# Queries of three attentions from raw rows and centred weights, with the norm's rate multiplied in afterwards

## The edit

A centred copy of each query weight (centring matrix times Wq) is made on TensorE and kept in SBUF: that of l0x ahead of the loop, those of l2x and l3x in each turn behind the output projection of l0x. The queries are products of this copy with the raw rows xs, issued right behind the variance products, and land in lin(u), where the centred rows were. VectorE multiplies them by the rate, for l0x and l2x in one operation ahead of the one with the bias, for l3x in the same operation as the constant. The normed rows and their write to SBUF are gone. Two unread products stand behind each of these norms instead of four, and the third pair of scores of slot 0 waits for the rate of slot 1.

```diff
--- before.py
+++ after.py
@@ -189,6 +189,7 @@
         peak = sb("peak", [128, 2, 4, 4])
         minus = sb("minus", [128, 4], BF16)
         value_bias = sb("value_bias", [128, 128])
+        centred_q = {tag: sb("centred_q_" + tag, [128, 128]) for tag in ("l0x", "l2x", "l3x")}
         bkm, bqm, part_scaled = (sb(name, [128, 4]) for name in ("bkm", "bqm", "part_scaled"))
         crest = sb("crest", [128, SLOTS, 4, 4, 4])
         beyond, beforeb, onesb = (sb(name, [128, 128], BF16) for name in ("beyond", "beforeb", "onesb"))
@@ -662,6 +663,11 @@
                 for u in U:
                     pe.wait_ge(*SCALAR[tag, "sq", u])
                     pe.matmul(aux(u), K["mean"], sq[:, u, :], start=True, stop=True).then_inc(*TENSOR.did(tag, "v", u))
+                if tag in centred_q:
+                    if tag == "l2x":
+                        pe.wait_ge(*SCALAR["centred q", "l3x"])
+                    for u in U:
+                        pe.matmul(lin(u), centred_q[tag][:], src(u), start=True, stop=True).then_inc(*TENSOR.did(tag + " q", u))
                 if tag in ("l0x", "l2x", "l3x", "l1c"):
                     pe.wait_ge(*VECTOR["a2" if tag == "l1c" else tag, "kv", 0])
                 unread(scb(0), behind)
@@ -688,6 +694,8 @@
                     if a == 0:
                         pe.wait_ge(*VECTOR[tag, "kv", u])
                         pe.wait_ge(*VECTOR[tag, "q", u])
+                    if u == 0 and a == 2 and dh == 8:
+                        pe.wait_ge(*SCALAR[tag, "rs", 1])
                     for b in (0, 1):
                         c = 2 * hf + b
                         at = slice(32 * c, 32 * c + 32)
@@ -1167,18 +1175,22 @@
             pe.wait_ge(*SCALAR["ctx sq"])
             pe.matmul(aux(1)[0:64, 0:NC], K["mean64"][0:64, :], sq[0:64, 0, 0:NC], start=True, stop=True)\
                 .then_inc(*TENSOR.did("ctx v"))
+            pe.wait_ge(loaded["l0"], 16)
+            pe.matmul(scb(1)[:, 0:128], K["centre"], W["l0"]["Wq"], start=True, stop=True).then_inc(*TENSOR.did("centred q", "l0x"))
             end_turn(pe, TENSOR, 1)
-            pe.wait_ge(loaded["l0"], 16)
 
             with pe.Fori(0, TURNS) as t:
 
                 unread(lin(0), 4)
                 pe.wait_ge(*VECTOR["begin", 1])
                 context_kv("l0x", W["l0"]["Wk"], W["l0"]["Wv"], cs, 8)
-                norm("l0x", lambda u: xs[:, u, :], lambda u: VECTOR["begin", u], 4)
-                linear("l0x q", W["l0"]["Wq"], lambda u: xn[:, u, :], lambda u: [VECTOR["l0x", "n", u]])
+                norm("l0x", lambda u: xs[:, u, :], lambda u: VECTOR["begin", u], 2)
                 cross("l0x", 8)
                 linear("l0x y", W["l0"]["Wo"], lambda u: xn[:, u, :], lambda u: [VECTOR["l0x", "o", u]])
+                for n, g in enumerate(("l2", "l3")):
+                    pe.wait_ge(loaded[g], 16)
+                    pe.matmul(scb(1)[:, 128 * n:128 * n + 128], K["centre"], W[g]["Wq"], start=True, stop=True)\
+                        .then_inc(*TENSOR.did("centred q", g + "x"))
 
                 for u in U:
                     pe.wait_ge(*VECTOR["l0x res", u])
@@ -1384,8 +1396,7 @@
                 pe.wait_ge(loaded["l2"], 16)
                 unread(scb(0), 6)
                 context_kv("l2x", w["Wk"], w["Wv"], cs, 8)
-                norm("l2x", lambda u: xs[:, u, :], lambda u: VECTOR["l1f res", u], 4)
-                linear("l2x q", w["Wq"], lambda u: xn[:, u, :], lambda u: [VECTOR["l2x", "n", u]])
+                norm("l2x", lambda u: xs[:, u, :], lambda u: VECTOR["l1f res", u], 2)
                 for u in U:
                     pe.wait_ge(*VECTOR["l2x q", u])
                     pe.wait_ge(*VECTOR["l2x", "kv", 1])
@@ -1470,8 +1481,7 @@
                 w = W["l3"]
                 pe.wait_ge(loaded["l3"], 16)
                 context_kv("l3x", w["Wk"], w["Wv"], cs, 8)
-                norm("l3x", lambda u: xs[:, u, :], lambda u: VECTOR["l2f res", u], 4)
-                linear("l3x q", w["Wq"], lambda u: xn[:, u, :], lambda u: [VECTOR["l3x", "n", u]])
+                norm("l3x", lambda u: xs[:, u, :], lambda u: VECTOR["l2f res", u], 2)
                 cross("l3x", 8)
                 linear("l3x y", w["Wo"], lambda u: xn[:, u, :], lambda u: [VECTOR["l3x", "o", u]])
                 unread(scb(3), 6)
@@ -1846,6 +1856,8 @@
             A(rs[0:64, 0, 0:NC], aux(1)[0:64, 0:NC], ACT.Ln, bias=eps[0:64, :]).then_inc(*SCALAR.did())
             act.wait_ge(*SCALAR.last())
             A(rs[0:64, 0, 0:NC], rs[0:64, 0, 0:NC], ACT.Exp, scale=-0.5).then_inc(*SCALAR.did("ctx rs"))
+            act.wait_ge(*TENSOR["centred q", "l0x"])
+            A(centred_q["l0x"][:], scb(1)[:, 0:128], ACT.Identity).then_inc(*SCALAR.did("centred q", "l0x"))
             end_turn(act, SCALAR, 1)
             act.wait_ge(loaded["l3"], 16)
             A(gate[:], W["l3"]["gates"], ACT.Tanh).then_inc(gated, 1)
@@ -1854,6 +1866,9 @@
                 exp_set()
                 norm("l0x")
                 cross("l0x", 8)
+                act.wait_ge(*TENSOR["centred q", "l3x"])
+                for n, tag in enumerate(("l2x", "l3x")):
+                    A(centred_q[tag][:], scb(1)[:, 128 * n:128 * n + 128], ACT.Identity).then_inc(*SCALAR.did("centred q", tag))
                 token_rstd("l0f a")
                 act.wait_ge(*VECTOR["l0f a", "offset"])
                 for i in range(4):
@@ -2046,6 +2061,12 @@
                     v.tensor_tensor(dst(u), lin(u), rs[:, u, :], ALU.mult).then_inc(*VECTOR.did(tag, "n", u))
                     then(u)
 
+            def scaled(tag, u):
+
+                v.wait_ge(*TENSOR[tag + " q", u])
+                v.wait_ge(*SCALAR[tag, "rs", u])
+                chain(v.tensor_tensor(xn[:, u, :], lin(u), rs[:, u, :], ALU.mult))
+
             def affine(name, u, dst, src, g, b):
                 v.wait_ge(*VECTOR.last())
                 v.tensor_scalar(dst[:, u, :], src[:, u, :], g, b, ALU.mult, ALU.add).then_inc(*VECTOR.did(name, u))
@@ -2386,10 +2407,9 @@
                         .then_inc(*VECTOR.did("begin", u))
 
                 context_kv("l0x", W["l0"]["bk"], 8)
-                norm("l0x", lambda u: xn[:, u, :])
-                for u in U:
-                    v.wait_ge(*TENSOR["l0x q", u])
-                    v.tensor_scalar(qT[:, u, 0, :], lin(u), W["l0"]["bq"], 8 ** -0.5, ALU.add, ALU.mult)\
+                for u in U:
+                    scaled("l0x", u)
+                    v.tensor_scalar(qT[:, u, 0, :], xn[:, u, :], W["l0"]["bq"], 8 ** -0.5, ALU.add, ALU.mult)\
                         .then_inc(*VECTOR.did("l0x", "q", u))
                 cross("l0x", 8)
                 v.wait_ge(gated, 1)
@@ -2580,10 +2600,9 @@
                 w = W["l2"]
                 v.wait_ge(loaded["l2"], 16)
                 context_kv("l2x", w["bk"], 8)
-                norm("l2x", lambda u: xn[:, u, :])
-                for u in U:
-                    v.wait_ge(*TENSOR["l2x q", u])
-                    v.tensor_scalar(qT[:, u, 0, :], lin(u), w["bq"], None, ALU.add).then_inc(*VECTOR.did("l2x q", u))
+                for u in U:
+                    scaled("l2x", u)
+                    v.tensor_scalar(qT[:, u, 0, :], xn[:, u, :], w["bq"], None, ALU.add).then_inc(*VECTOR.did("l2x q", u))
                 for u in U:
                     v.wait_ge(*TENSOR["l2x S", u])
                     softmax_sub(scb(u)[:, 0:4 * KC].rearrange("p (j k) -> p j k", j=4), pX(u)[:, 0], sm(u, 0, 4), 2)\
@@ -2641,10 +2660,10 @@
                     residual("l2f res", u, aux(u), 6)
 
                 context_kv("l3x", 0.0, 8)
-                norm("l3x", lambda u: xn[:, u, :])
                 for u in U:
                     v.wait_ge(*TENSOR["l3x q", u])
-                    v.tensor_scalar(qT[:, u, 0, :], lin(u), 8 ** -0.5, None, ALU.mult)\
+                    v.wait_ge(*SCALAR["l3x", "rs", u])
+                    v.scalar_tensor_tensor(qT[:, u, 0, :], lin(u), 8 ** -0.5, rs[:, u, :], ALU.mult, ALU.mult)\
                         .then_inc(*VECTOR.did("l3x", "q", u))
                 cross("l3x", 8)
                 for u in U:
```

## What the kernel has to compute

```python
def _layernorm(x, axis=-1, eps=1e-05):
    m = jnp.mean(x, axis=axis, keepdims=True)
    v = jnp.var(x, axis=axis, keepdims=True)
    return (x - m) / jnp.sqrt(v + eps)

# reference():
x = x + tanh(g_xattn[0]) * _L0_xattn_ref(_layernorm(x), ctx, ctx, Wq, bq, Wk, bk, Wv, bv, Wo, bo)   # 16 heads of 8
...
x = x + tanh(g_xattn[2]) * _L2_xattn_ref(_layernorm(x), ctx, ctx, Wq, bq, Wk, bk, Wv, bv)           # one head of 128
...
x = x + tanh(g_xattn[3]) * _L3_xattn_ref(_layernorm(x), ctx, Wq, Wkv, Wo)                           # 16 heads of 8, no bias
```

## The kernel as it stood

| what | value |
|---|---|
| median of three runs | 1670.46 us |
| the profiled execution's own time | 1676.56 us |
| its span in the profile | 1674.8 us |
| mean granted clock of TensorE | 0.97 |
| busy: PE, DVE, ACT, POOL | 1505.6, 857.0, 753.2, 150.1 us |
| chain that ended last, by engine | PE 78%, DVE 11%, ACT 6%, issue 2% |

### Profiler output for the unedited kernel

How to read it: one execution, slowest core, us unless ns; L and a number is a source line. 1 busy time by engine, 2 the same in 40 slices (tenths; PEclk the granted TensorE clock), 3 DMA queues, 4 the chain that set the end, 5 groups by cost and what they waited for, 6 DMA issues and landing times.

```text
span 1674.8 us, 22216 instructions
## 1 busy us (share of the span) xinstructions
PE 1505.6 (90%) x8890; PEld 672.2 (40%) x8928; DVE 857.0 (51%) x1670; ACT 753.2 (45%) x1325; POOL 150.1 (9%) x209
## 2 busy tenths in 40 slices
PE   5869999999999989988799999999999999888296
PEld 2333323343444447523233333434444357333294
DVE  3385677452665552434756883634664442464212
ACT  2554556436454244244555556255453253442043
POOL 0000111100022000000001112000111000020331
PEclk9999999999999999999999999999999899999598
DMA  5000000000000100000000000000001000030341
GB/s 208 1 1 1 1 2 1 1 0 1 1 1 1 51 1 1 1 2 1 1 1 1 1 1 1 0 1 0 1 1 51 1 0 1 1 88 1 102 130 63
DMA packets 18106, 30.29 MB, mean 18 GB/s; under 512 B 4640, under 2 KB 12640, under 8 KB 17104
## 3 DMA queue, kind: packets, MB, share of 16 engines
q1 hardware_dynamic: 16752, 26.23, 4.9%
q0 software_dynamic: 1248, 2.59, 0.5%
HBM read 23.62 MB, written 5.19 MB: 17 GB/s over the span
## 4 chain that ended last, share of the span: by engine, by line
PE 78%; DVE 11%; ACT 6%; issue 2%; DMA 1%; POOL 1%; PEldq 0%; SPq 0%; POOLq 0%; ACTq 0%; PEld 0%; DVEq 0%
PE ps L848 8%; PE ps L957 5%; PE ps L722 4%; PE ps L894 4%; PE ps L1449 3%; PE ps L1435 3%; PE ps L760 3%; PE ps L1090 3%; PE ps L1010 2%; PE ps L907 2%; PE ps L661 2%; PE ps L988 2%; PE ps L699 2%; PE ps L695 2%; PE ps L1347 2%
## 5 line engine op out<-in xcount | busy, mean ns | idle before, releaser
L2152 DVE TENSOR_REDUCE peak<-ps 128x1 f32<-128x512 f32 x256 | 163.1, 683 | 84.1 <-PE ps L848 84.0
L1764 ACT ACTIVATE big<-ps 128x512 f32<-128x512 f32 x256 | 138.3, 596 | 108.6 <-PE ps L886 107.9
L1787 ACT ACTIVATE big<-ps 128x512 f32<-128x512 f32 (+3 forms) x256 | 101.2, 436 | 101.4 <-PE ps L988 100.4
L877 PE MATMUL ps<-qT,pp 32*128 32x512 f32 x512 | 144.4, 639 | 0.0
L848 PE MATMUL ps<-pp,qT 32*128 32x512 f32 x512 | 142.9, 639 | 1.4 <-ACT pp L1887 1.4
L2197 DVE TENSOR_REDUCE crest<-ps 128x2 f32<-128x512 f32 (+3 forms) x128 | 105.4, 825 | 56.2 <-PE ps L963 55.9
L988 PE MATMUL ps<-qT,pp 32*128 32x128 f32 (+3 forms) x512 | 123.1, 479 | 0.0
L655 PE MATMUL ps<-w1q,identb 128*128 128x512 bf16 x318 | 90.9, 397 | 27.4 <-DVE small L2343 5.7
L1692 ACT ACTIVATE big<-ps 77x1024 f32<-77x1024 f32 x96 | 93.1, 1016 | 49.3 <-PE ps L722 49.2
L2094 DVE TENSOR_REDUCE small<-ps 128x8 f32<-128x616 f32 x96 | 76.8, 800 | 71.6 <-PE ps L695 46.4
L957 PE MATMUL ps<-pp,qT 32*128 32x384 f32 (+3 forms) x512 | 105.3, 480 | 3.5 <-DVE crest L2197 1.5
(11 more groups left out here) (492 smaller groups left out, 2617.5 us busy)
## 6 DMA issues: line engine op xcount, KB each, us to landing
big<-in_w SPq DMA_DIRECT2D x23, 256.0 KB, 3.1
pt<-in_l2w SPq DMA_DIRECT2D x2, 2048.0 KB, 8.4
w_l<-in_l SPq DMA_DIRECT2D x1, 3086.0 KB, 18.1
pp<-in_w SPq DMA_DIRECT2D x1, 2048.0 KB, 9.6
big<-by_expert SPq DMA_DIRECT2D x23, 66.0 KB, 2.0
by_expert<-cst SPq DMA_DIRECT2D x1, 1472.0 KB, 16.4
cst<-in_const SPq DMA_DIRECT2D x1, 1427.5 KB, 7.1
w_l<-in_l SPq DMA_DIRECT2D x1, 1218.0 KB, 9.3
```

The costliest lines, as they stand in the source:

```text
L877: pe.matmul(a1_bank(y), keyT(u, k)[at, 128 * j:128 * j + 128], qT[at, u, k, :], start=True, stop=False, tile_position=(32 * c, 0))
L1764: A(prob(m)[:, TURN_OF[g], :], a1_bank(tplace(m, g)), ACT.Exp).then_inc(*SCALAR.did("a1", "exp", m, g))
L1787: A(prob(m)[:, TURN_OF[g], lo:512], tbank(tplace(m, g))[:, lo:512], ACT.Exp)\
L2152: v.tensor_reduce(peak[:, p // 4 % 2, i, c:c + 1], rbank(ring(p, c)), AX.X, ALU.max)\
```

## Forecast, written ahead of the run

The prediction took the path, not an engine's load, as the bound. Its terms, 2 turns x (1.6 + 1.2 + 1.3) = 8.2 us, less one, gave 7 us and 1663 us, range 1656 to 1670.

## Timing with the edit

New time over old: 0.9952, so close to no change.

The changed kernel took 1667.0 us, the median of 20 runs (1658.1 to 1678.14); the kernel before, in 20 runs, 1676.06 us (1666.45 to 1681.86). The ratio is 0.9952 with a 95% interval of 0.9933 to 0.9972: faster by about 0.5%, some 8 us. The profiled execution took 1666.68 us.

A forecast was written before the change was run, and what follows sets the result against it.

The forecast's parts named there:

- these places lie on the path: Three attentions, each run twice: nothing else of the kernel can run beside this piece, so its chain bounds the time.
- l3x, forecast 1.6 us: In attention l3x, two query products take the place of unread ones during the rate's wait: scores 1.6 us earlier per turn.
- l2x, forecast 1.2 us: In attention l2x, VectorE chains two operations per slot, multiply then bias: ready at 605.4 instead of 606.63, 1.2 us per turn.
- l0x, forecast 1.3 us: In attention l0x, the same two VectorE operations, multiply and bias: about 1.3 us gained per turn.
- the centring costs nothing: Three 128-column centrings of weights and their copies stand where TensorE and ScalarE wait for VectorE: no cost.
- One microsecond taken off: Second slots of the attentions may give some time back to VectorE's chain: one us off the summed gain.
- the 8.2 summed: Gain of the three attentions over two turns, 2 x (1.6 + 1.2 + 1.3) us, before the deduction.
- the 7 us forecast: Whole kernel: the gain left after one us was taken off the sum of 8.2 us.
- The rival, a clock that falls in the scores: Fewer unread products slow TensorE's clock in six 5 us stretches: 15 us lost against 8 gained, 1678 us; chance called little.
- 1663 us forecast: Whole kernel's time after a 7 us gain; chance 0.40 faster by over 0.5%, 0.55 within, 0.05 slower.

## Looking back

### Why the prediction was right, and which of its terms were off

The main cause of the gain: the two query products of each attention run on TensorE while ScalarE makes the rate, instead of behind it, where they had to wait for rows scaled by VectorE. Over the six places (three attentions, two turns) the path from the variances to the first use of the scores became 7.8 us shorter, 31.8 to 24.0, and the kernel is faster by a ratio of 0.9952 (0.9933 to 0.9972), about 8 us. With the products held back until the rate was there, four unread products in the wait as before and all else of the change in place, only 2.7 us of the 7.8 remained. (Four unread products or two made no difference in the old order: 31.78 and 31.76 us.) So 5.2 us are the overlap, and 2.7 the shorter work behind the rate: in l3x one operation of VectorE instead of two, 0.7 us each time, in the others 0.3.

- That these places lie on the path and a shorter one goes through to the end: held in the main. At the same mean granted clock of 0.971 the kernel took 1674.2 us before and 1666.6 after, 7.6 us less, but by a straight line through the runs at all clocks it is 6.1 us (two standard errors 0.7), so up to 2 us of the path's gain may be lost elsewhere.
- l3x, forecast 1.6 us earlier scores from TensorE's order (two products of 0.86 us each, two unread ones, switching): it was 1.52 us. TensorE's order does set it: with two more unread products the scores came 0.43 us later, 0.9 us after the queries were there. The Trainium skill, page "FP8 and Floating Point Precision", section "TensorE Precision Notes", says that true float32 takes four passes through the array; the trace agrees, with float32 products following each other at 0.86 us and bf16 ones of the same width at about 0.22 (four unread ones were busy for 1.03 us, two for 0.59).
- l2x, forecast 1.2 us with both operations of VectorE in the chain: 1.14 us by VectorE's first read of the scores. The bias operation, which I had bounded by the multiply's 0.69 us, took 0.49 from SBUF, where it had taken 0.75 from PSUM. The first query was there 0.12 us later than forecast (1.49 us behind the first load instead of 1.37), and the two errors partly cancel. The Trainium skill, page "VectorE: DVE Perf Modes", section "Why PSUM operands drop a tier", says that an operand in PSUM holds a float32 operation at the basic rate; the two durations agree.
- l0x, forecast 1.3 us: 1.19 in the first turn, 1.29 in the second.
- That the centring costs nothing: held, 81.0 us for the stretch both before and after.
- One microsecond taken off because second slots may give some back: no such loss showed. From the first Ln of each attention to ScalarE's last work on slot 1 in it (in l2x to the next norm's square of slot 1) the six distances are shorter by 7.95 us, against 7.8 at the scores of slot 0. The 0.4 us missing to the 8.2 summed are lost in the single places, up to slot 0's scores. If about 6 us is what the time gained, the 7 us forecast came near it for another reason than the one given.
- The rival, a clock that falls in the scores for want of unread products: it did not happen there. The granted clock was 1.00 in the 5 us behind each changed norm. The scores in l3x follow each other at the 1.04 us of before (693.31, 694.35, 695.39; the third pair has the added wait), and the old kernel with only two unread products behind these norms took 0.9988 of its time (0.9968 to 1.0007). Farther behind, the clock did fall: in layer 2's experts, right behind l2x, the changed kernel lost 1.69 us in one of its two turns, with a granted clock of 0.57 for 4 us. With four unread products in the changed order both turns took 76.2 us instead of 74.55; in the three kernels without the overlap none of six turns did. One profiled execution of each kernel doesn't show that the change is the cause.
- The time itself, 1663 us forecast and 1667.0 measured: the base was off more than the difference. The three runs of before that I started from had a median of 1670.46 us; the 20 runs beside the changed kernel have 1676.06, and 29 others 1677.72. I had put no term for that spread. The base was 5.6 us too low and the difference of the two medians, 9.1 us, was 2.1 more than the 7 forecast, so the two errors partly cancel. That part is luck. Whether the gain is over or under 0.5% the runs don't decide, as the interval of the ratio lies on both sides of 0.995.

What stays open: the kernel's time moves by some 15 us between runs with the clock that is granted to it, and it is not settled whether a change in the order of work alters how often the clock falls elsewhere. The three slower turns of layer 2's experts and the 6.1 us where the path gave 7.8 point that way, but more profiled executions would have to show it. The kernel whose query products wait for the rate had a median clock of 0.971 in its runs, the one before 0.967. At an estimated 10.2 us for 0.01, from the line through all runs, that is 4 us, most of what its ratio of 0.996 shows beyond the 2.7 us that its path was shortened by.

### What to carry to other kernels

Where a norm's rate multiplies a linear map, the map can be applied to the raw rows while the rate is made, if the centring is folded into the weights ahead of time; the gain is read from the path, as the products' time behind the rate, and not from the work saved. After the move, look at which engine's own order releases the next step: here even filler work behind the products costs again, 0.43 us for two unread ones in l3x, while in l2x nothing was left of it by the next norm. A term as small as this is measured by a distance between two events on the path, and the run times are compared at the same granted clock, with runs at many clock values and not at one.

### What the runs showed of the hardware

- The clock moves the time more than the change does. The same 174 us of untouched work (1152 to 1155 matmul records) took 174.0, 169.7 and 166.5 us at a mean granted clock of 0.95, 0.98 and 1.00 in three kernels' profiles, with VectorE's and ScalarE's busy times equal within 0.1 us. Whole runs of the kernel before lay at 1666.3 to 1666.8 us with a mean clock of 0.976 and at 1677.7 to 1681.0 with 0.965.
- A float32 tensor_scalar over 128x512 that adds a bias took 0.75 us from PSUM and 0.49 from SBUF on VectorE (with constants alone, as in l3x before, 0.69 from PSUM). So where the rate's multiply moves behind the products and writes SBUF, the bias operation that reads it wins back 0.26 us of the multiply's 0.69.
- The same work is not always granted the same clock. Behind l2x TensorE was busy for 9.42 of 12 us, then for 6.00 of 6, and in the first turn of the changed kernel the granted clock of the 4 us behind that was 0.57; 1.69 us were lost. In the second turn, with the same 9.42 of 12 and 6.00 of 6, it stayed at 1.00.
